# A vision tower with a mixture of experts: gating moved into the attention, expert inputs scattered by region, gated rows in tile order

## The edit

The gating is cut into batches of four tiles (two batches of two at the end), each in eight stages that are put behind units of the attention; the last batch stays behind it. Each expert has a region of 4097 rows in HBM, cleared in the first stage, and each token's row of `h` is scattered there twice; a slot tile gathers its 128 rows from the region. A short table gives each slot tile its expert and rows. The gated rows are stored in slot order by ScalarE's queue, and the last stage gathers each token's two rows. There TensorE adds `h` by a matmul with the identity, into four PSUM buffers. The experts wait for each expert's weights singly.

```diff
+BATCHES = tuple((4 * b, 4) for b in range(TILES // 4 - 1)) + ((TILES - 4, 2), (TILES - 2, 2))
+M_LAST = TOKENS // (2 * P) + 1
...
+                def clear(t):
+                    act.wait_ge(zeros_ready, 1)
+                    empty = S["x_rows"].rearrange("n d -> (n d)").rearrange("(p k c) -> k p c", p=P, c=REGION)
+                    act.dma_start(empty[t], zeros[:, :]).then_inc(S["x_zeroed"], 16)
...
+def gate_step(nc, dve, G, b, stage):
...
+    elif stage == 5:
+        one_hot(oh1)
+        nc.vector.tensor_tensor(G["assigned"][:, 0:n, :], oh0, oh1, ALU.add).then_inc(s["g_assigned"], 1)
...
+def gate_place(nc, pe, G, b):
+    n = BATCHES[b][1]
+    a = G["assigned"]
+    before, total = G["ps"][:, 0:n * EXPERTS], G["ps"][:, 4 * EXPERTS:5 * EXPERTS]
+    pe.wait_ge(G["s"]["g_assigned"], b + 1)
+    wait(pe, G["s"]["g_slot"], b)
+    nc.tensor.matmul(before, G["lower"][:, :], a[:, 0:n, :].rearrange("p t e -> p (t e)"), start=True, stop=False,
+                     skip_group_check=True)
+    for t in range(n - 1):
+        for later in range(t + 1, n):
+            nc.tensor.matmul(before[:, later * EXPERTS:(later + 1) * EXPERTS], G["ones"][:, :], a[:, t, :],
+                             start=False, stop=t == n - 2, skip_group_check=True)
+    for t in range(n):
+        ins = nc.tensor.matmul(total, G["ones"][:, :], a[:, t, :], start=t == 0, stop=t == n - 1,
+                               skip_group_check=True)
+    ins.then_inc(G["s"]["g_placed"], 1)
...
+def gate_scatter(nc, pool, G, b, i):
...
+    nc.gpsimd.indirect_dma_start(G["x_rows"], bass.IndirectOffsetOnAxis(ap=G["slot"][:, ch, t:t + 1], axis=0),
+                                 G["h"][:, t, :], None).then_inc(G["s"]["x_out"], 16)
...
+def gate_slots(m, u):
+    if m % 2 == 0 and 4 <= m <= M_LAST - 3:
+        return (((m - 4) // 2, u),)
+    if m % 2 and 5 <= m <= M_LAST - 2:
+        return (((m - 5) // 2, 4 + u),)
+    if m >= M_LAST - 1:
+        return tuple((len(BATCHES) - 3 + m - (M_LAST - 1), 2 * u + i) for i in range(2))
+    return ()
...
 # attention, TensorE, end of unit u (VectorE: gate_step at the same place; ScalarE: gate_exp at stage 0)
+                        for b, stage in gate_slots(m, u):
+                            if stage == 5:
+                                gate_place(nc, pe, S["gate"], b)
...
 # gating block: SyncE loads the weights per expert, then the output weights; VectorE
+                        sp.dma_start(bias[:, e, :], A["be"][:, e * 2 * FF:(e + 1) * 2 * FF]).then_inc(e_w_in[e], 16)
+                    for half, x in ((0, wo_hi), (1, wo_lo)):
+                        sp.dma_start(x[:, :], S["w_parts"][half, E, :, 0:FC * DIM]).then_inc(s["e_out_in"], 16)
...
+                    for stage in range(8):
+                        gate_step(nc, dve, gate, len(BATCHES) - 1, stage)
...
 # slot tiles: VectorE before its first tile, GpSimd, ScalarE
+                dve.wait_ge(G["out_in"], 48)
...
-                    nc.gpsimd.indirect_dma_start(G["g_rows"],
-                                                 bass.IndirectOffsetOnAxis(ap=G["dest"][:, i:i + 1], axis=0),
-                                                 g[i % 4][:, :], None).then_inc(s[f"m_g_out{i % 4}"], 16)
...
+                    act.dma_start(G["g_rows"].rearrange("(i p) f -> p i f", p=P)[:, bass.ds(i, 1), :].rearrange(
+                        "p a f -> p (a f)"), g[place][:, :]).then_inc(s[f"m_g_out{place}"], 16)
...
 # last stage: SyncE, GpSimd, VectorE, TensorE
-                        sp.dma_start(pair_g[place][:, :, :], rows[:, bass.ds(t, 1), :, :].rearrange(
-                            "p a ch f -> p (a ch) f")).then_inc(s[f"c_g_in{place}"], 16)
...
+                    for ch in range(2):
+                        wait_apart(pool, s["c_mixed"], t - 3)
+                        nc.gpsimd.indirect_dma_start(pair_g[t % 4][:, ch, :], None, G["g_rows"],
+                                                     bass.IndirectOffsetOnAxis(ap=G["row"][:, ch, t:t + 1], axis=0)
+                                                     ).then_inc(s[f"c_g_in{t % 4}"], 16)
...
+                for t in range(4):
+                    gather(t)
+                for t in range(N + 2):
+                    if on(t + 4, N):
+                        gather(t + 4)
+                    if on(t - 2, N):
+                        root(t - 2, t % 2)
...
-                    nc.vector.tensor_tensor(h[:, t, :], ps_y[u][:, :], h[:, t, :], ALU.add).then_inc(s["c_res"], 1)
...
+                    nc.tensor.matmul(ps_y[place][:, :], ident[:, :],
+                                     h[:, bass.ds(t, 1), :].rearrange("p a d -> p (a d)"), start=True, stop=False)
```

More of the change, by code:

```diff
@@ L941, in _, with gate_buffers @@
                     down(2 * pair + 1, 1)
+def gate_buffers(S):
+    sb = S["sb"]
+    G = {n: sb("g_" + n, [P, 4, EXPERTS]) for n in ("d", "p", "pm", "sel", "pos")}
+    G["oh"] = [sb(f"g_oh{ch}", [P, TILES, EXPERTS]) for ch in range(2)]
+    G.update({n: sb("g_" + n, [P, 4]) for n in ("mx", "se", "cm", "v0", "v1")})
+    G.update(logit=sb("logit", [P, TILES, EXPERTS]), rank=sb("rank", [P, EXPERTS]),
+             first=sb("first_slot", [P, EXPERTS]), used=sb("used", [P, EXPERTS]),
+             assigned=sb("assigned", [P, 4, EXPERTS], BF16), slotf=sb("slotf", [P, 2, TILES]),
+             slot=sb("slot", [P, 2, TILES], U32), share=[sb(f"share{ch}", [P, TILES]) for ch in range(2)],
+             lower=sb("lower", [P, P], BF16), ones=sb("ones", [P, P], BF16),
+             ps=S["ps"]("ps_gate", [P, 5 * EXPERTS]), x_rows=S["x_rows"], h=S["h"], links=[0])
+    G["s"] = {n: S["sem"](n) for n in ("g_logit_in", "g_link", "g_d", "g_exp", "g_assigned", "g_placed", "g_slot",
+                                       "g_used", "g_consts", "x_out")}
+    return G
@@ new lines, in gate_step, with link, over_e, over_t @@
+def gate_step(nc, dve, G, b, stage):
+    t0, n = BATCHES[b]
+    s = G["s"]
+    d, p, pm, sel, pos = (G[x][:, 0:n, :] for x in ("d", "p", "pm", "sel", "pos"))
+    oh0, oh1 = (G["oh"][ch][:, t0:t0 + n, :] for ch in range(2))
+    mx, se, cm, v0, v1 = (G[x][:, 0:n] for x in ("mx", "se", "cm", "v0", "v1"))
+    def link(ins):
+        G["links"][0] += 1
+        ins.then_inc(s["g_link"], 1)
+        dve.wait_ge(s["g_link"], G["links"][0])
+    def over_e(x):
+        return x.unsqueeze(2).to_broadcast([P, n, EXPERTS])
+    def over_t(x):
+        return x[:, :].unsqueeze(1).to_broadcast([P, n, EXPERTS])
+    def highest(x, v):
+        link(nc.vector.tensor_reduce(v, x, AX.X, ALU.max))
+        link(nc.vector.tensor_tensor(sel, x, over_e(v), ALU.is_equal))
+        link(nc.vector.tensor_tensor(sel, sel, over_t(G["rank"]), ALU.mult))
+    def one_hot(oh):
+        link(nc.vector.tensor_reduce(cm, sel, AX.X, ALU.max))
+        link(nc.vector.tensor_tensor(oh, sel, over_e(cm), ALU.is_equal))
+    if stage == 0:
+        dve.wait_ge(s["g_logit_in"], t0 + n)
+        if b == 0:
+            dve.wait_ge(s["g_consts"], 16 * 5)
+        logit = G["logit"][:, t0:t0 + n, :]
+        link(nc.vector.tensor_reduce(mx, logit, AX.X, ALU.max))
+        nc.vector.tensor_tensor(d, logit, over_e(mx), ALU.subtract).then_inc(s["g_d"], 1)
+    elif stage == 1:
+        dve.wait_ge(s["g_exp"], b + 1)
+        link(nc.vector.tensor_reduce(se, p, AX.X, ALU.add))
+        link(nc.vector.reciprocal(se, se))
+        link(nc.vector.tensor_tensor(p, p, over_e(se), ALU.mult))
+    elif stage == 2:
+        highest(p, v0)
+    elif stage == 3:
+        one_hot(oh0)
+        link(nc.vector.scalar_tensor_tensor(pm, oh0, -4.0, p, ALU.mult, ALU.add))
+    elif stage == 4:
+        highest(pm, v1)
+    elif stage == 5:
+        one_hot(oh1)
+        nc.vector.tensor_tensor(G["assigned"][:, 0:n, :], oh0, oh1, ALU.add).then_inc(s["g_assigned"], 1)
+    elif stage == 6:
+        link(nc.vector.tensor_tensor(se, v0, v1, ALU.add))
+        link(nc.vector.tensor_scalar(se, se, 1e-9, None, ALU.add))
+        link(nc.vector.reciprocal(se, se))
+        for ch, v in ((0, v0), (1, v1)):
+            link(nc.vector.tensor_tensor(G["share"][ch][:, t0:t0 + n], v, se, ALU.mult))
+    elif stage == 7:
+        base = G["first"] if b == 0 else G["used"]
+        dve.wait_ge(s["g_placed"], b + 1)
+        link(nc.vector.tensor_tensor(pos, G["ps"][:, 0:n * EXPERTS].rearrange("p (t e) -> p t e", e=EXPERTS),
+                                     over_t(base), ALU.add))
+        link(nc.vector.tensor_tensor(G["used"][:, :], G["ps"][:, 4 * EXPERTS:5 * EXPERTS], base[:, :], ALU.add))
+        for ch, oh in ((0, oh0), (1, oh1)):
+            link(nc.vector.tensor_tensor(sel, oh, pos, ALU.mult))
+            link(nc.vector.tensor_reduce(G["slotf"][:, ch, t0:t0 + n], sel, AX.X, ALU.add))
+        nc.vector.tensor_copy(G["slot"][:, :, t0:t0 + n], G["slotf"][:, :, t0:t0 + n]).then_inc(s["g_slot"], 1)
@@ L944, in cross_head_attention, with scatter_slots @@
+def scatter_slots(m, u):
+    last = len(BATCHES) - 3
+    if m == M_LAST - 1:
```

(93 more changed lines are left out.)

249 lines of the change are left out of this document (85 added, 164 removed).

## The program it belongs to

```python
def _L1_ffn_ref(x, Wg, W1, b1, Wo, bo):
    gate_scores = softmax(jnp.einsum('btd,ed->bte', x, Wg))           # 8 experts
    topk_val, topk_idx = jax.lax.top_k(gate_scores, 2)
    topk_val = topk_val / (topk_val.sum(axis=-1, keepdims=True) + 1e-9)
    comb = (one_hot(topk_idx, E) * topk_val[..., None]).sum(axis=-2)
    out = jnp.zeros_like(x)
    for e in range(E):
        a, b = jnp.split(jnp.einsum('btd,hd->bth', x, W1[e]) + b1[e], 2, axis=-1)
        g = a * sigmoid(b)                                             # 512 wide
        out = out + (jnp.einsum('bth,dh->btd', g, Wo) + bo) * comb[..., e:e+1]
    return out
...
h = _layernorm(h + _L1_attn_ref(h, ...))
h = _layernorm(h + _L1_ffn_ref(h, ...))
```

## The kernel as it stood

| stretch, us | what runs | TensorE busy | VectorE busy | GpSimd busy | granted clock |
|---|---|---|---|---|---|
| 560 to 1107 (547.0) | cross-head attention | 524.0 | 397.1 | 106.8 | 0.98 |
| 1107 to 1161 (54.0) | gating block | 8.6 | 42.3 | 16.5 | 0.55 |
| 1161 to 1385 (224.0) | 72 slot tiles | 213.3 | 93.1 | 140.2 | 0.98 |
| 1385 to 1400 (15.0) | from experts to last stage | 2.2 | 2.4 | 1.0 | 0.58 |
| 1400 to 1497 (97.0) | mixing, output, last norm | 66.7 | 76.2 | 30.2 | 0.98 |

### Profiler output for the unedited kernel

One profiled execution on the slowest core, in us unless ns is written; L12 is line 12 of the kernel. 1 busy time (PEld: TensorE's weight loads), 2 busy tenths in 40 slices (PEclk: granted clock), 3 DMA queues, 4 the chain that ended last, 5 costly groups with the idle time before them and its releaser, 6 DMA issues. The chain is left out here.

```text
span 1496.9 us, 38465 instructions
## 1 busy us (share of the span) xinstructions
PE 1256.6 (84%) x13824; PEld 906.7 (61%) x13825; DVE 1042.4 (70%) x2154; ACT 782.3 (52%) x1486; POOL 493.3 (33%) x610
## 2 busy tenths in 40 slices
PE   5799999995966568999999999999732899999576
PEld 3577777774233347887887888888621344444354
DVE  4888888885888646777777777777658344443587
ACT  3355555552955444555555555555411566665354
POOL 2233333331635301221212121121104566666223
PEclk9899999997965599999999999999965899999899
DMA  7020200000000365333344444333345233333674
GB/s 304 2 86 3 86 2 2 3 2 1 0 0 0 129 133 146 93 93 97 93 114 104 113 103 120 93 93 97 96 159 228 96 130 133 131 132 125 214 213 147
DMA packets 176273, 146.47 MB, mean 98 GB/s; under 512 B 139904, under 2 KB 149248, under 8 KB 174976
## 3 DMA queue, kind: packets, MB, share of 16 engines
q1 hardware_dynamic: 165904, 115.15, 26.3%
q0 software_dynamic: 9216, 28.32, 5.5%
q10 hardware_dynamic: 1008, 0.98, 0.2%
HBM read 91.47 MB, written 52.95 MB: 96 GB/s over the span
## 5 line engine op out<-in xcount | busy, mean ns | idle before, releaser
L1242 POOL TENSOR_TENSOR normed<-probs,inv 128x512 f32<-128x512 f32 x64 | 66.7, 1042 | 430.6 <-DVE inv L1326 430.6
L1341 DVE TENSOR_TENSOR oT_lo<-ps_o,oT_hi 64x256 bf16<-64x256 f32 x256 | 108.1, 422 | 97.2 <-ACT oT_hi L1207 94.6
L85 PE MATMUL ps_p<-h1T_hi,wqkv_hi 128*128 128x256 bf16 x512 | 141.9, 277 | 7.8 <-DVE h1T_lo L1271 6.4
L86 PE MATMUL ps_p<-h1T_lo,wqkv_hi 128*128 128x256 bf16 x512 | 141.1, 276 | 0.0
L87 PE MATMUL ps_p<-h1T_hi,wqkv_lo 128*128 128x256 bf16 x512 | 140.9, 275 | 0.0
L1801 ACT COPY ps_eu<-bias_e 128x1024 f32 x72 | 73.1, 1017 | 89.8 <-DVE g L1838 81.4
L1162 ACT COPY qkv<-ps_p 64x512 f32<-64x512 f32 x128 | 73.5, 575 | 88.3 <-PE ps_p L87 87.6
L1877 PE MATMUL ps_eu<-we_hi,xT_hi 128*128 x288 | 110.7, 384 | 6.6 <-issue 3.3
L1207 ACT CAST oT_hi<-ps_o 64x256 bf16<-64x256 f32 x256 | 93.7, 366 | 38.9 <-PE ps_o L1465 36.6
L1877 PE MATMUL ps_eu<-we_lo,xT_hi 128*128 x288 | 110.2, 383 | 0.0
L1877 PE MATMUL ps_eu<-we_hi,xT_lo 128*128 x288 | 110.2, 383 | 0.0
(11 more groups left out here) (287 smaller groups left out, 3740.5 us busy)
## 6 DMA issues: line engine op xcount, KB each, us to landing
value_rows<-v_tok SPq DMA_DIRECT2D x128, 128.0 KB, 2.5
v_in<-value_rows SPq DMA_DIRECT2D x32, 512.0 KB, 4.2
pair_g<-gated_rows SPq DMA_DIRECT2D x32, 512.0 KB, 4.4
patches<-patches_in SPq DMA_DIRECT2D x3, 3072.0 KB, 10.2
ew_f<-we_in SPq DMA_DIRECT2D x16, 512.0 KB, 4.2
expert_weights<-ew_hi SPq DMA_DIRECT2D x17, 256.0 KB, 2.0
expert_weights<-ew_lo SPq DMA_DIRECT2D x17, 256.0 KB, 2.4
qkv<-fold_in SPq DMA_DIRECT2D x2, 2048.0 KB, 19.0
```

Source lines behind the costliest of these rows:

```text
L85: nc.tensor.matmul(out, sh, mh, start=first and k == 0, stop=False)
L86: nc.tensor.matmul(out, sh, ml, start=False, stop=False)
L1341: ins = nc.vector.tensor_tensor(lo[q, pp], src[64 * pp:64 * pp + 64, ip], hi[q, pp], ALU.subtract)
```

## Expected

TensorE was taken to bound the attention, VectorE the gating and last stage, where GpSimd's gathers would then set the pace. Terms -21 + 25 + 10 + 2 made +16 us, +13 with absorption: 1514 us, range 1488 to 1530.

## Timing with the edit

The kernel now needs 7.7% more time.

The changed kernel took 1617.21 us, median of four runs (1616.03 to 1618.14), against 1501.31 us in the same comparison: a ratio of 1.077 (95% interval 1.075 to 1.079), slower by 116 us. The change was forecast slower, at 1514 us; the size was missed by 103 us.

What follows compares the result with a forecast made beforehand.

Steps and rivals of the forecast that it cites:

- TensorE's waits: Attention, six odd rounds: TensorE stands about 4 us each for VectorE's one-hots; with the placing, plus 25 us in all.
- gating work in its drain: Attention's tail: about 6 us more of gating there, counted before the first gated tile near 1151 us.
- the way to the first gated tile: Between attention and experts: last weight load sets the first gated tile, near 1151 us instead of 1172.5; minus 21 us net.
- the experts: Experts stage: the extra register waits cost about 2 us.
- the last stage: GpSimd's two gathers and root make 3.48 us a tile against 2.92: plus 18 us, less about 8, so plus 10.
- the clears: First stage: clearing the experts' regions costs almost nothing.
- some absorption: Attention: some of TensorE's added waiting is absorbed, making the sum of +16 us +13.
- a small term for the placing itself: Attention, odd rounds: the placing itself takes near 1 us each time, within the plus 25 us.
- The 8 us that a quicker start was to return: Last stage: a shorter start gives back about 8 us of the plus 18 over 32 tiles.
- The strongest way to the other side: Attention and last stage: TensorE's waits mostly absorbed, GpSimd's gathers hidden, about 1483 us; any faster outcome had chance 0.27.

## Afterwards

### Why the forecast had the right side and the wrong size

**The step that failed.** The forecast named the right wait in the attention's rounds and the right engine in the last stage, and so had the right side, but its prices were wrong, and all in the same direction. It gave 31 us to the attention (25 for TensorE's waits, 6 for gating work in its drain), -27 to the way to the first gated tile, 2 to the experts, 10 to the last stage and nothing to the clears: +16, and +13 with some absorption. The traces show +90.7, -15.5, +6.8, +32.2 and +3.0. It priced each wait of TensorE without the slow stretch behind it, put nothing on the constants at the attention's head, and priced the drain and GpSimd's tile too low.

**The main cause.** The changed kernel is slower by 116 us mainly because of three delays that it brings, and each was taken away alone. TensorE, which bounds the attention, stands for VectorE's one-hots at each placing and then runs at the lower clock: with the placing one unit later the kernel took 1577.9 us instead of 1617.2, 39.3 less. GpSimd issues two gathers a tile in the last stage, with no time to spare: with contiguous loads by SyncE in their place, which leave out the choice of rows, it took 1570.8 us, 46.5 less. The head of the attention stands until small constants land behind a 2 MB load: with their use moved to a later round it took 1597.0 us, 20.2 less. All three edits together gave 1512.2 us, 105 less. The other 11 us over the kernel before (13 between the two traces) are a balance, which no run took apart: gating work that stays inside the attention and its drain (29 us), slower experts (8) and a later start (4), against a shorter gating stretch (14) and a faster last stage with its start (13).

**TensorE stands about 4 us at each placing: right in the wait, short in what follows it.** The forecast read this from TensorE's scores starting 3.3 us ahead of the end of VectorE's unit, plus three small operations; the trace shows 3.82 us. It then took the wait, with a small term for the placing itself, as the whole price: six waits, 25 us in the attention. But each wait is followed by a stretch at 1.2 GHz: the scores behind it took 1.98 us instead of 1.15, and 256-column matmuls began every 0.21 us instead of every 0.11, and the mean granted clock of such a round was 0.92 instead of 1.00. From the start of the scores to the first projection behind the next transposes it took 5.09 us (733.80 to 738.89) instead of 2.84 (806.05 to 808.89), some 2.25 us more. In all a pair of rounds took 8.9 us more than before, where the forecast's sum makes a little over 4: the wait and its clock are 5.4 of them by the run with the placing moved, and the gating work that this run kept is 3.5, for which the forecast had only the placing itself. The rounds between the first and the last came to +46.3 us.

**The absorption that the forecast allowed hardly came.** It let some of the waits be absorbed by slack. TensorE is busy for 31.6 us of a 35.0 us round without a placing, and each of the five pairs was 8.2 to 9.5 us longer than before. A wait and the slow stretch behind it add up to about 6.1 us, of which moving the placing gave back 5.4, so at most a small part was absorbed.

**The head of the attention: not seen at all, +19.8 us.** The forecast followed the gating's operations but not the two lines that prepare them. They are ScalarE's wait for five small loads, ahead of its evacuations, and TensorE's wait for ScalarE. A load of 4 KB took 19.0 us to land behind a 2 MB one on the same queue, at 538.1 us, 0.9 behind that one (515.8 + 21.4 = 537.2), where 8 KB issued ahead of it took 4.3 us. With the copy and its wait moved to a later round, TensorE's first projection waited 6.5 us instead of 25.9, and the first round took 15.2 us, as before. The Trainium skill says on its page "DMA: Bandwidth & Descriptors", in the section "Two DMAs through the same engine are not ordered", that within one queue of one DMA engine descriptors start in order. The trace agrees, by those two landings.

**The drain: priced at 6 us, part of +24.5.** When the projections have run out, nothing covers a chain. There two batches put two stages behind each unit, and one placing waited 7.7 us. The stretch also has one of the six ordinary waits. Moving the placing gave back 14 us of this stretch (106.0 us instead of 119.9); what makes up the other 10 us was not tried.

**The way to the first gated tile: the bound was right, the starting time was not.** The forecast said that the last weight load would set this tile, and it does: the load landed at 1248.6 us, the tile came at 1250.7, and the gating's table had long been done, at 1223.2. It holds it by about 3 us only: the sigmoid that this tile also needs ended at 1247.7, since the first gather of tokens waits for SyncE's last issue at 1233.4. But the loads started 8.5 us behind the last logits, against 2.1 before, and from first issue to last landing they took 39.4 us instead of 35. The stretch fell by 15.5 us, where the forecast, counted from the last logits, had 27. The trace shows what lengthened the start: SyncE had reached the end of the attention's block at 1201.4 us and VectorE at 1203.3, but GpSimd, with the scatters that the change gives it, only at 1208.9, and the loads begin 0.3 us later. The forecast had no term for that. No run took the scatters away.

**The last stage: GpSimd was the right bound at too low a price, and the credit was wrong.** The forecast priced a gather at 1.25 us from the experts stage and a tile at 3.48 us. In the last stage a gather takes 1.10 us with 0.38 idle, 1.48 in all, and the period is 3.87 us. The 8 us that a quicker start was to return were 0.2: the first tile still waited for its gathers, whose second landed at 1480.6 us, when that tile began. At the very end GpSimd reached the end of its block at 1613.9 us, 2.7 behind SyncE's at 1611.2. So the stage cost +32.4 us, where the forecast had +18 and 8 back. With contiguous loads its period was 2.60 us, below the 2.90 of before.

**Smaller terms.** Experts: 2 us forecast, 6.8 measured, made up of a first interval of 5.0 instead of 2.9 us and a period of 3.05 instead of 2.98 us; that the added register waits cause it was only argued. Clears of the regions: almost nothing forecast; the way to the attention's first tile took 3.0 us more, and no run shows whether the clears cause it.

**The strongest way to the other side**, that TensorE's waits are absorbed and the gathers hide, would have needed the kernel with the placing moved and the gathers removed; even with the head repaired too, that kernel stays at 1.007 times the time before.

### What to carry to other kernels

Before work is moved into a stage that one engine fills, follow every wait that this puts on that engine, in its program order, the preparation of constants and the drain too, and price each wait with the clock that follows it. A consumer on the bounding engine belongs one unit behind its producer: that one line was worth 39 us here. When loads move to an engine that must issue them one by one, add its issue times to everything else it does in a period and compare the sum with the period before, at the price seen beside this stage's work. And look which engine reaches the end of each block last: here GpSimd's scatters held back the next block's loads.

### What the hardware showed that was not expected

- After 3.82 us in which TensorE stood still, it ran at half the clock for the scores and most of the next projection; without that wait the same rounds show 1.00.
- GpSimd's issue of an indirect gather took 0.95 us on average in the experts stage and 1.10 us in the last stage, with 0.38 instead of 0.30 us between two. The gathered rows are twice as wide there, but width is not the reason: the last stage's first fourteen gathers, of the same rows, took 0.94 to 1.05 us with 0.30 between them until the first root (1475.70 to 1493.11 us). The longer ones begin with the roots: the first gather behind a root follows it by 0.46 us, and the second, beside which VectorE is at work all the time, took 1.04 to 1.38 us in all but one tile. Which of the two engines' work it is was not tried.
- Where GpSimd has issued indirect transfers in a block, its `DRAIN` at the block's end takes some microseconds, and it can come last of all engines. At the end of the attention it ended at 1208.9 us, 4.6 us behind the last scatter's issue and 3.2 us behind its landing (1205.7); in the kernel before, at the end of the experts, it took 3.2 us (1388.8 to 1391.9) with the last scatter already landed at 1388.5. In the last stage it took 5.6 us with gathers in that block, and 0.2 us with SyncE's loads in their place. What GpSimd does in that time, the traces don't say.
